# Opening and hand-over reordered, and two of the first four x tiles sent by ScalarE's queue

## The chip, the cores and the metric

The kernel runs as one program on the 8 cores of one Trainium2 chip. Each core does one of the 8 sequences of the batch, with no exchange between cores. The metric is the device time in microseconds (us) of the slowest core. Before the change it was 1095.61 us (median of 3 runs, 1094.46 to 1095.69).

A core has TensorE (PE, matmuls), VectorE (DVE), ScalarE (ACT), GpSimd (POOL) and the sync engine (SP, which here only starts transfers). All x loads, weight loads and DMA transposes run on the same 16 DMA engines, whoever starts them.

## The reference, cut to what matters

For each of the 8 sequences (2048 tokens, 1024 wide), in float32:

```python
xn = layernorm(x)                                  # no scale, no shift
K, V = split(xn @ W.T)
a = softmax(xn @ K.T + causal_mask) @ V            # xn itself is the query
x1 = x + (xn + a)
z = rails_up(rails(layernorm(x1)))                 # 4 heads x 64 rails, block diagonal, 16 -> 16 -> 64
y = x1 + gelu(z) @ w_cproj.T                       # exact gelu, z is 16384 wide
```

## The kernel before, in words

**Tiling.** A sequence is 16 tiles (`q`, `NT`) of 128 tokens. `x_t` holds them in float32, `xl_fm` the normalised tokens in bf16 with the features on the partitions. The program has three stages.

**1. Opening and values.** For each tile the chain is: load from memory (`d_x[q]`), DVE statistics (`v_norm1`), ACT's small norm operations and the normalised tile into `xlroll` (`a_norm1`, `a_norm1_out`), PE transposes (`t_norm_transpose`), a DVE copy into `xl_fm` (`v_norm_out`), and then the value matmuls (`t_values(qt, c0, c1)`, two matmuls for each of 8 chunks c of `wv_bf`). The 8 chunks are loaded by POOL's queue (`d_wv[c]`). `t_busy(n)` runs n small matmuls on a constant, whose result nobody uses, to keep PE occupied. In the sync engine's queue x tiles 4, 5 and 6 are held back until chunks 2, 4 and 6 of the weights have landed. PE transposes tile 4 only when ACT has copied out the values of tile 0 (`a_ve`, 1), and ACT does that behind its work on x tile 4.

**2. Keys and attention.** Keys, scores, row maximum, exponential, DMA transpose of the probabilities, and their product with the values (`t_prob_values`). `v_attend(q)` normalises the result and adds it to `x_t`; `v_stats` takes the statistics of the second norm, `a_norm2` and `g_norm2` make its output, the sync engine transposes it by DMA into `xl_fm` (`d_l2[q]`).

**3. Feed-forward.** 64 blocks Bk of 2 tiles j (pi = 2 Bk + j). The rails (`t_rails`) fill four PSUM banks, ACT takes them through gelu into `h`. The product with `w_cproj` is done as seven products of half size (`t_p1` to `t_p7`, four matmuls of 512 columns each) from sums and differences that DVE (`v_S1` to `v_S4`) and POOL (`g_T1` to `g_T4`) form. They accumulate in banks 0 to 3; DVE drains them (`v_drain`, `v_cpe`) into `x_t` and `U`. P6 adds to what P1 left in bank 0, and may start only when DVE has drained P1 (`v_cpe` 6 pi + 1); P3 waits in the same way for the drain of P5, P4 for that of P7.

**The hand-over** from stage 2 to stage 3 is the place of the second half of the change. DVE has in its order: T2 and T4 (they wait for the load of `whi`), attend(14), statistics of tile 14, S3, S1, S2, S4, attend(15), and then the first drain. ACT has between its gelu calls the norms of tiles 13, 14 and 15; Ln and Gelu lie in different tables, so it loads a table at each change.

Every engine works through its own order as written; nothing is scheduled at run time. What sets the time is therefore who waits for whom.

## Time and profile before

| what | us |
|---|---|
| median of 3 runs | 1095.61 |
| the profiled execution | 1095.29 |
| its span on the slowest core (core 2) | 1093.8 |
| spans of the 8 cores | 1088.3 to 1093.8 |
| PE busy in the span | 1071.1 (98%) |
| DVE busy | 786.3 (72%) |
| ACT busy | 476.2 (44%) |
| POOL busy | 437.5 (40%) |

The span runs from the first to the last instruction of a core. The profiled execution took 1.5 us more than the span of its slowest core. PE is busy nearly throughout, but busy time at the low clock counts as busy too, so the granted clock has to be read beside it.

### The profile page before, as it was taken

The numbers are of one execution on the slowest core, as the hardware profiler recorded it, in microseconds if no ns is written. First come the engines' busy times: TensorE is split into PE (matmuls) and PEld (weight loads), VectorE is DVE, ScalarE is ACT, GpSimd is POOL, SyncE is SP. The second block draws the span as 40 slices with busy tenths as digits, with TensorE's granted clock in tenths as the row PEclk, the third lists the DMA queues.
The fourth block names the chain that finished last, engine by engine and source line by source line (L and its number), as shares of the span: only waits on it lengthen the run. The fifth ranks groups of instructions, "written<-read, shape, count | busy, mean of one in ns | idle before, by whom it ended". The sixth has DMA issues, their size and how long they took to land.

```text
span 1093.8 us, 17652 instructions; the slowest of 8 cores (1088.3 to 1093.8 us)
## 1 busy us (share of the span) xinstructions
PE 1071.1 (98%) x5337; PEld 475.0 (43%) x5444; DVE 786.3 (72%) x1212; ACT 476.2 (44%) x609; POOL 437.5 (40%) x461
## 2 busy tenths in 40 slices
PE   7999999998999999999999999999999999999998
PEld 5444444443444444444444444444444444444443
DVE  3740355448888778888777878787878878888787
ACT  3813332236444444444444444444444444444442
POOL 3420011134535361616262625343443526161655
PEclk9999999999999999999999999999999999999999
DMA  9934034383540404040504132231404050404034
GB/s 193 251 59 78 13 52 75 59 128 63 88 78 1 79 1 78 1 79 1 78 2 77 17 61 34 45 49 30 70 9 78 1 78 1 78 1 78 1 125 185
DMA packets 66200, 67.47 MB, mean 62 GB/s; under 512 B 42048, under 2 KB 42304, under 8 KB 65856
## 3 DMA queue, kind: packets, MB, share of 16 engines
q0 software_dynamic: 21024, 39.86, 23.4%
q1 hardware_dynamic: 45088, 26.48, 9.7%
q8 instruction: 50, 0.82, 0.3%
q14 instruction: 38, 0.31, 0.1%
HBM read 88.08 MB, written 8.39 MB: 88 GB/s over the span
## 4 chain that ended last, share of the span: by engine, by line
PE 91%; DMA 3%; issue 2%; DVE 2%; ACT 0%; POOL 0%; POOLq 0%; DVEq 0%; SPq 0%; ACTq 0%
PE PS L593 70%; PE PS L535 5%; PE PS L478 5%; PE PS L585 4%; PE PS L561 4%; PE PS L494 3%; DMA abB<-abp 2%; DMA whi<-wcT 1%; DMA x_t<-x 1%; PE PS L460 1%; DVE x_t L804 0%; DVE U L804 0%; ACT xlroll L970 0%; DVE bnst L849 0%; PE PS L548 0%
## 5 line engine op out<-in xcount | busy, mean ns | idle before, releaser
L804 DVE TENSOR_TENSOR x_t<-PS,x_t 128x512 f32<-128x512 f32 x638 | 437.7, 687 | 163.7 <-PE PS L593 161.4
L1030 ACT ACTIVATE h<-PS 128x2048 bf16<-128x2048 f32 x128 | 240.2, 1877 | 191.7 <-PE PS L585 191.7
L593 PE MATMUL PS<-T,h 128*128 128x512 bf16 x1012 | 260.6, 380 | 1.1 <-issue 1.0
L320 POOL TENSOR_TENSOR T<-wlo 128x512 bf16<-128x512 bf16 x64 | 72.0, 1152 | 292.1 <-DVE S L842 284.3
L320 POOL TENSOR_TENSOR T<-whi,T 128x512 bf16<-128x512 bf16 x120 | 139.0, 1190 | 56.3 <-DVE S L842 54.2
L986 ACT COPY x_t<-PS 128x512 f32<-128x512 f32 x128 | 74.6, 583 | 185.8 <-PE PS L593 185.8
L593 PEld LDWEIGHTS PS<-T,h 128*128 128x128 bf16 x1020 | 94.7, 98 | 119.8 <-issue 14.0
L593 PE MATMUL PS<-T,S 128*128 128x512 bf16 x500 | 129.8, 379 | 3.1 <-DVE x_t L804 2.3
L593 PE MATMUL PS<-whi,h 128*128 128x512 bf16 x495 | 130.3, 380 | 1.4 <-DVE U L804 0.6
L593 PE MATMUL PS<-whi,S 128*128 128x512 bf16 x501 | 129.8, 379 | 1.7 <-DVE x_t L804 0.9
L593 PE MATMUL PS<-wlo,h 128*128 128x512 bf16 x491 | 128.7, 379 | 1.1
L593 PE MATMUL PS<-wlo,S 128*128 128x512 bf16 x495 | 128.7, 379 | 0.7
L982 ACT COPY PS<-x_t 128x512 f32<-128x512 f32 x128 | 75.7, 591 | 78.1 <-DVE x_t L804 78.1
L804 DVE TENSOR_TENSOR U<-PS,U 128x512 f32<-128x512 f32 x120 | 81.5, 680 | 0.6 <-PE PS L593 0.6
L320 POOL TENSOR_TENSOR wlo<-whi,wlo 128x512 bf16<-128x512 bf16 x64 | 77.8, 1244 | 7.5 <-DMA whi<-wcT 5.2
L593 PEld LDWEIGHTS PS<-T,S 128*128 128x128 bf16 x512 | 49.8, 98 | 63.8 <-issue 4.3
L593 PEld LDWEIGHTS PS<-whi,S 128*128 128x128 bf16 x512 | 48.5, 97 | 64.8 <-issue 12.6
L593 PEld LDWEIGHTS PS<-wlo,h 128*128 128x128 bf16 x512 | 50.1, 98 | 60.4
L593 PEld LDWEIGHTS PS<-wlo,S 128*128 128x128 bf16 x508 | 49.6, 98 | 59.9 <-issue 0.2
L303 POOL TENSOR_SCALAR xlroll<-x_t,rstd,nmr 128x1024 bf16<-128x1024 f32 x15 | 18.8, 1256 | 132.1 <-ACT nmr L1022 132.1
L593 PEld LDWEIGHTS PS<-whi,h 128*128 128x128 bf16 x512 | 45.0, 98 | 59.7 <-issue 14.3
L309 POOL DMA_DIRECT2D wlo<-wcT x64 | 34.8, 556 | 66.8 <-PE PS L593 64.4
(88 smaller groups left out, 974.7 us busy)
## 6 DMA issues: line engine op xcount, KB each, us to landing
wlo<-wcT POOLq DMA_DIRECT2D x64, 256.0 KB, 7.6
whi<-wcT POOLq DMA_DIRECT2D x64, 256.0 KB, 10.9
x_t<-x SPq DMA_DIRECT2D x16, 512.0 KB, 9.6
y<-x_t SPq DMA_DIRECT2D x17, 256.0 KB, 2.3
y<-x_t SPq DMA_DIRECT2D x7, 512.0 KB, 2.7
wv_bf<-wvT POOLq DMA_DIRECT2D x8, 256.0 KB, 16.1
wk_bf<-wkT POOLq DMA_DIRECT2D x8, 256.0 KB, 6.8
abA<-abp POOLq DMA_DIRECT2D x1, 1024.0 KB, 11.4
```

The source lines that it names most:

```text
L309: e.dma_start(out=wlo[u % 2][:, i, :], in_=wc_h[zc * 128:(zc + 1) * 128, :]).then_inc(d_wlo[u % 2], 16)
L320: i = e.tensor_tensor(out=out[:, z, :], in0=a[:, z, :], in1=b[:, z, :], op=ALU.subtract)
L478: i = e.matmul(PS[:, po + eh * 512: po + eh * 512 + 512], xl_fm[:, c, qt * 128:(qt + 1) * 128], wv_bf[:, c, eh * 512:(eh + 1) * 512], star ...
L494: i = e.matmul(bank(bk + kbb), wk_bf[:, c, j * 128:(j + 1) * 128], xl_fm[:, c, t0:t0 + 512], start=(c == 0), stop=(c == NCH - 1))
L535: return e.matmul(PS[:, po:po + wdt], xl_fm[:, c, q * 128:(q + 1) * 128], kf[:, c, kb * 512:kb * 512 + wdt], start=(c == 0), stop=(c == NC ...
L561: i = e.matmul(bank(4 + 2 * (q % 2) + eh), PT_of(q)[:, kt, :], vt[:, kt, eh * 512:(eh + 1) * 512], start=(kt == 0), stop=(kt == q))
L585: i = e.matmul(bank(bk + zi).rearrange("p (s t) -> p s t", s=2), railw[r0:r0 + 32, cc, hh, :], rows[r0:r0 + 32], start=True, stop=True)
L593: i = e.matmul(bank(bk), A[:, z, j * 128:(j + 1) * 128], B[:, z, :], start=(first and z == 0), stop=(z == 3), skip_group_check=True)
L804: e.tensor_tensor(out=acc, in0=bank(bk), in1=acc, op=ALU.add).then_inc(v_cpe, 1)
L982: e.copy(out=bank(3), in_=x_t[:, pi % 8, 0:512]).then_inc(a_pre, 1)
L986: e.copy(out=x_t[:, pi % 8, 0:512], in_=bank(3)).then_inc(a_out, 1)
L1030: e.activation(out=h[Bk % 2][:, R % 2, :, :, :].rearrange("p z s t -> p z (s t)"), in_=bank(bk, 4).rearrange("p (z k) -> p z k", k=512), f ...
```

## The change

It has four parts.

1. **x tiles 1 and 3** are started by ScalarE's queue, at the head of its program; the sync engine starts 0, 2 and then 4 on. Tile 4 now waits for weight chunk 1 instead of 2 (tiles 5 and 6 for 4 and 6 as before).
2. **Opening.** DVE takes the statistics of tile 2 before it copies tile 1 out. PE runs 16 filler matmuls instead of 20, then the values of tiles 0 and 1 with chunk 1, then the transposes of tile 2, then 16 more filler matmuls.
3. **First drain.** In the hand-over DVE drains P1 before attend(15).
4. **Two norms.** The statistics of tile 14 move from before S3 to behind the copy into `U`, and ACT takes the norms of tiles 14 and 15 together; two table changes go. So that this is safe, the output of tile 14 gets a buffer of its own (`xl14`), S2 of block 1 waits for tile 10's transpose instead of tile 14's, and POOL's norms of tiles 14 and 15 wait for the products of tiles up to 13 (`p_pv` 14).

```diff
--- before.py
+++ after.py
@@ -57,7 +57,7 @@
     chalf = sb("chalf", [128, 1], F32, 67392)
     cneg1 = sb("cneg1", [128, 1], F32, 67424)
     cone = sb("cone", [128, 1], F32, 67456)
-    warm = sb("warm", [128, 6], F32, 67488)
+    warm = sb("warm", [128, 4], F32, 67488)
     wk_bf = sb("wk_bf", [128, 8, 1024], BF16, 68096)
     wv_bf = sb("wv_bf", [128, 8, 1024], BF16, 84480)
 
@@ -77,6 +77,7 @@
 
 
     U = sb("U", [128, 8, 512], F32, 68096)
+    xl14 = sb("xl14", [128, 1024], BF16, 207360)
     xl15 = sb("xl15", [128, 1024], BF16, 209408)
     wlo = [sb("wlo0", [128, 4, 1024], BF16, 92672), sb("wlo1", [128, 4, 1024], BF16, 182784)]
     whi = [sb("whi0", [128, 4, 1024], BF16, 141824), sb("whi1", [128, 4, 1024], BF16, 190976)]
@@ -151,7 +152,7 @@
         return PT_last if q == 15 else PT_lo[q % 2] if q < 8 else PT_hi[q % 2]
 
     def xl2(q):
-        return xl15[:] if q == 15 else xlroll[:, q % 4, :]
+        return xl15[:] if q == 15 else xl14[:] if q == 14 else xlroll[:, q % 4, :]
 
     NP = 12
 
@@ -177,9 +178,9 @@
 
 
     def sync_program(e):
-        for q in range(NT):
+        for q in (0, 2) + tuple(range(4, NT)):
             if 4 <= q <= 6:
-                e.wait_ge(d_wv[2 * (q - 3)], 16)
+                e.wait_ge(d_wv[(1, 4, 6)[q - 4]], 16)
             e.dma_start(out=x_t[:, q, :], in_=x_h[q * 128:(q + 1) * 128, :]).then_inc(d_x[q], 16)
         for q in range(NP, NT):
             e.wait_ge(a_xl, q + 1)
@@ -298,8 +299,8 @@
         e.wait_ge(a_nm2, q + 1)
         if q >= 4:
             e.wait_ge(d_l2[q - 4], 16)
-        if q == 15:
-            e.wait_ge(p_pv, NT)
+        if q >= 14:
+            e.wait_ge(p_pv, 14)
         e.tensor_scalar(out=xl2(q), in0=x_t[:, q, :], scalar1=rstd[:, q:q + 1],
                         scalar2=nmr[:, q:q + 1], op0=ALU.mult, op1=ALU.add).then_inc(g_xl2, 1)
 
@@ -353,10 +354,11 @@
         t_norm_transpose(e, 1, 1)
         t_values(e, 0, 0, 1)
         t_values(e, 1, 0, 1)
-        t_busy(e, 20)
-        t_norm_transpose(e, 2, 0)
+        t_busy(e, 16)
         t_values(e, 0, 1, 2)
         t_values(e, 1, 1, 2)
+        t_norm_transpose(e, 2, 0)
+        t_busy(e, 16)
         t_values(e, 2, 0, 2)
         for qt in range(3):
             t_values(e, qt, 2, 3)
@@ -693,8 +695,8 @@
         v_norm1(e, 0)
         v_norm1(e, 1)
         v_norm_out(e, 0, 0)
+        v_norm1(e, 2)
         v_norm_out(e, 1, 1)
-        v_norm1(e, 2)
         v_norm1(e, 3)
         v_norm_out(e, 2, 0)
         v_norm_out(e, 3, 1)
@@ -732,7 +734,7 @@
                 v_T4(e)
             if 2 <= q <= NT:
                 v_attend(e, q - 2)
-            if 2 <= q <= NT:
+            if 2 <= q < NT:
                 e.wait_ge(v_x2, q - 1)
                 v_stats(e, q - 2, v_bn2, v_aggr2)
             if q == NT:
@@ -746,9 +748,9 @@
                 tt = pi % 8
                 if pi == 8 * NU - 1:
                     break
+                v_drain(e, pi, 1, 0, x_t[:, tt, 0:512])
                 if pi == 0:
                     v_attend(e, NT - 1)
-                v_drain(e, pi, 1, 0, x_t[:, tt, 0:512])
                 if 1 <= Bk < NB - 1 and j == 1:
                     v_S1(e, Bk + 1)
                 v_drain(e, pi, 2, 1, x_t[:, tt + 8, 512:1024])
@@ -769,6 +771,9 @@
                     v_S4(e, Bk + 1)
                 if Bk == 0 and j == 1:
                     v_S1(e, 1)
+                if pi == 0:
+                    e.wait_ge(v_x2, NT - 1)
+                    v_stats(e, NT - 2, v_bn2, v_aggr2)
                 v_drain(e, pi, 5, 1, x_t[:, tt, 512:1024])
                 if Bk == 0 and j == 1:
                     v_S2(e, 1)
@@ -829,7 +834,7 @@
         i = Bk % 2
         e.wait_ge(v_s1, Bk + 1)
         if Bk == 1:
-            e.wait_ge(d_l2[14], 16)
+            e.wait_ge(d_l2[10], 16)
         e.tensor_tensor(out=S2[i][:], in0=S1(i), in1=A11(i), op=ALU.subtract).then_inc(v_s2, 1)
 
     def v_S4(e, Bk):
@@ -883,6 +888,8 @@
 
 
     def scalar_program(e):
+        for q in (1, 3):
+            e.dma_start(out=x_t[:, q, :], in_=x_h[q * 128:(q + 1) * 128, :]).then_inc(d_x[q], 16)
         e.wait_ge(g_const, 1)
         a_table(e, AF.Ln, 0)
         for q in range(10):
@@ -920,9 +927,6 @@
         a_norm2(e, NT - 3)
         a_table(e, AF.Gelu, 2)
         a_gelu_out(e, 1, 0)
-        a_table(e, AF.Ln, 3)
-        a_norm2(e, NT - 2)
-        a_table(e, AF.Gelu, 4)
         for Bk in range(NB):
             if Bk == 0:
                 a_first_half(e, 0)
@@ -930,9 +934,10 @@
                 a_first_half_out(e, 0)
                 a_gelu_out(e, 3, 4)
                 a_first_half(e, 1)
+                a_norm2(e, NT - 2)
                 a_norm2(e, NT - 1)
                 a_first_half_out(e, 1)
-                a_table(e, AF.Gelu, 5)
+                a_table(e, AF.Gelu, 3)
                 continue
             if Bk < NB - 1:
                 a_gelu_out(e, 2 * Bk + 2, 4)
```

**Where the instructions stand.** PE at the opening, from the transposes of tile 1 (line L460, transposes from `xlroll`; L488, filler on `eye`; L478, values). Before:

```order
L460 MATMUL PS<-eye,xlroll 128x128 [waits a_xl]
L460 MATMUL PS<-eye,xlroll 128x128 x7
L478 MATMUL PS<-wv_bf,xl_fm 128x512 [waits v_lnTe,d_wv0]
L478 MATMUL PS<-wv_bf,xl_fm 128x512
L478 MATMUL PS<-wv_bf,xl_fm 128x512 [waits v_lnTe]
L478 MATMUL PS<-wv_bf,xl_fm 128x512
L488 MATMUL PS<-eye 128x128 x20
L460 MATMUL PS<-eye,xlroll 128x128 [waits a_xl,v_lnTe]
L460 MATMUL PS<-eye,xlroll 128x128 x7
L478 MATMUL PS<-wv_bf,xl_fm 128x512 [waits d_wv1]
L478 MATMUL PS<-wv_bf,xl_fm 128x512 x3
L478 MATMUL PS<-wv_bf,xl_fm 128x512 [waits v_lnTe]
```

After (the same lines are L462, L490 and L480):

```order
L462 MATMUL PS<-eye,xlroll 128x128 [waits a_xl]
L462 MATMUL PS<-eye,xlroll 128x128 x7
L480 MATMUL PS<-wv_bf,xl_fm 128x512 [waits v_lnTe,d_wv0]
L480 MATMUL PS<-wv_bf,xl_fm 128x512
L480 MATMUL PS<-wv_bf,xl_fm 128x512 [waits v_lnTe]
L480 MATMUL PS<-wv_bf,xl_fm 128x512
L490 MATMUL PS<-eye 128x128 x16
L480 MATMUL PS<-wv_bf,xl_fm 128x512 [waits d_wv1]
L480 MATMUL PS<-wv_bf,xl_fm 128x512 x3
L462 MATMUL PS<-eye,xlroll 128x128 [waits a_xl,v_lnTe]
L462 MATMUL PS<-eye,xlroll 128x128 x7
L490 MATMUL PS<-eye 128x128 x16
```

Four value matmuls have moved from behind the transposes of tile 2 to before them, and filler stands on both sides.

DVE at the opening (statistics L849 and L850, copy of the transposes L857). Before:

```order
L849 BN_STATS bnst<-x_t 128x6 [waits d_x1]
L850 BN_STATS bnst<-x_t 128x6
L852 BN_AGGR mv<-bnst 128x2 [waits v_bn]
L857 COPY xl_fm<-PS 128x8x128 [waits p_lnT] x2
L849 BN_STATS bnst<-x_t 128x6 [waits d_x2]
L850 BN_STATS bnst<-x_t 128x6
L852 BN_AGGR mv<-bnst 128x2 [waits v_bn]
L849 BN_STATS bnst<-x_t 128x6 [waits d_x3]
```

After (L854, L855, L862):

```order
L854 BN_STATS bnst<-x_t 128x6 [waits d_x1]
L855 BN_STATS bnst<-x_t 128x6
L857 BN_AGGR mv<-bnst 128x2 [waits v_bn]
L862 COPY xl_fm<-PS 128x8x128 [waits p_lnT]
L854 BN_STATS bnst<-x_t 128x6 [waits d_x2]
L855 BN_STATS bnst<-x_t 128x6
L857 BN_AGGR mv<-bnst 128x2 [waits v_bn]
L862 COPY xl_fm<-PS 128x8x128 [waits p_lnT]
```

The second copy was joined to the first (x2); now it stands behind the statistics of tile 2, which wait for `d_x2`.

DVE at the hand-over, from the reciprocal of attend(14) (L877; attend L881, S3 L820, S1 L826, S2 L833, S4 L842, drains L804, copy into `U` L765). Before:

```order
L877 RECIPROCAL rl<-rsum 128x1
L881 SCALAR_TENSOR_TENSOR x_t<-PS,rl,x_t 128x1024
L849 BN_STATS bnst<-x_t 128x6
L850 BN_STATS bnst<-x_t 128x6
L852 BN_AGGR mv<-bnst 128x2
L820 TENSOR_TENSOR S_0_97<-h_93 128x1024
L826 TENSOR_TENSOR h_93<-h_93 128x4x256
L833 TENSOR_TENSOR S_0_95<-h_93 128x1024
L842 TENSOR_TENSOR S_0_99<-h_93,S_0_95 128x1024
L877 RECIPROCAL rl<-rsum 128x1
L881 SCALAR_TENSOR_TENSOR x_t<-PS,rl,x_t 128x1024
L804 TENSOR_TENSOR x_t<-PS,x_t 128x512 x3
```

After (reciprocal L882, attend L886, S3 to S4 L825 to L847, drains L809, copy L767):

```order
L882 RECIPROCAL rl<-rsum 128x1
L886 SCALAR_TENSOR_TENSOR x_t<-PS,rl,x_t 128x1024
L825 TENSOR_TENSOR S_0_98<-h_94 128x1024
L831 TENSOR_TENSOR h_94<-h_94 128x4x256
L838 TENSOR_TENSOR S_0_96<-h_94 128x1024
L847 TENSOR_TENSOR S_0_100<-h_94,S_0_96 128x1024
L809 TENSOR_TENSOR x_t<-PS,x_t 128x512
L882 RECIPROCAL rl<-rsum 128x1
L886 SCALAR_TENSOR_TENSOR x_t<-PS,rl,x_t 128x1024
L809 TENSOR_TENSOR x_t<-PS,x_t 128x512 x2
L767 COPY U<-PS 128x512
L854 BN_STATS bnst<-x_t 128x6
```

The statistics of tile 14 are gone from before S3 and stand behind the copy into `U`; the first drain stands before attend(15).

## Rows read from the trace of the kernel before

**Rows 1.** The page, chain that ended last, share by engine.
```profile
PE 91%; DMA 3%; issue 2%; DVE 2%; ACT 0%; POOL 0%; POOLq 0%; DVEq 0%; SPq 0%; ACTq 0%
```

**Rows 2.** The cores: span and mean granted TensorE clock.
```profile
core 0: 1088.3 us, clock 0.999
core 1: 1092.4 us, clock 0.997
core 2: 1093.8 us, clock 0.998
...
core 6: 1092.9 us, clock 1.000
```

**Rows 3.** Core 2, x loads 0 to 3: issue ns, issue times; time to landing.
```profile
L183 SPq DMA_DIRECT2D x_t<-x x4: 395/418/432, 1.1 to 2.4; - x4
...
DMA to landing us min/median/max: 4.6/8.1/12.4
```

**Rows 4.** Core 2, x loads 1 and 2 alone.
```profile
L183 SPq DMA_DIRECT2D x_t<-x x2: 412/418/424, 1.5 to 2.0; - x2
...
DMA to landing us min/median/max: 6.6/8.1/9.6
```

**Rows 5.** Core 2, x load 4 alone.
```profile
L183 SPq DMA_DIRECT2D x_t<-x x1: 328/328/328, 18.0 to 18.0; - x1
...
DMA to landing us min/median/max: 8.4/8.4/8.4
```

**Rows 6.** Core 2, the 8 loads of the value weights.
```profile
L237 POOL DMA_DIRECT2D wv_bf<-wvT x8: 543/569/704, 1.7 to 5.6; - x8
...
DMA to landing us min/median/max: 10.6/16.1/22.7
```

**Rows 7.** Timeline of core 2, opening: start, duration, what, [idle before <-releaser].
```profile
13.09 0.69 DVE L857 COPY xl_fm<-PS 128x1024 bf16<-128x1024 bf16 x1 [1.79 <-PE PS L460]
13.70 0.68 DVE L849 BATCH_NORM_STATS2 bnst<-x_t 128x6 f32<-128x512 f32 x1
...
17.95 1.01 PE L460 MATMUL PS<-eye,xlroll 128*128 128x128 bf16 x8 [2.31 <-ACT xlroll L970]
...
18.75 4.35 PE L478 MATMUL PS<-wv_bf,xl_fm 128*128 128x512 bf16 x14
...
23.61 9.01 PE L478 MATMUL PS<-wv_bf,xl_fm 128*128 128x512 bf16 x41
```

**Rows 8.** Core 2, a stretch of the opening: busy by engine, PEclk, DMA share, GB/s.
```profile
18.00:21.00 3.00, 3.00 (x14) 1.60 (x15) 0.69 (x1) 1.80 (x5) 2.00 (x2) 0.50 1.07 163
```

**Rows 9.** Core 6, who waited for whom from 18 to 36 us.
```profile
PE PS L460 <- ACT vt L990: 1.2, 1, 1.2
```

**Rows 10.** Timeline of core 2, hand-over.
```profile
246.87 1.23 DVE L809 TENSOR_TENSOR T<-whi,T 128x2048 bf16<-128x2048 bf16 x1 [2.87 <-DMA whi<-wcT]
...
251.75 0.69 DVE L849 BATCH_NORM_STATS2 bnst<-x_t 128x6 f32<-128x512 f32 x1
...
253.26 0.71 DVE L820 TENSOR_TENSOR S<-h 128x1024 bf16<-128x1024 bf16 x1
...
257.37 0.69 DVE L842 TENSOR_TENSOR S<-h,S 128x1024 bf16<-128x1024 bf16 x1 [0.17 <-DVE S L833]
...
258.23 1.28 DVE L881 SCALAR_TENSOR_TENSOR x_t<-PS,rl,x_t 128x1024 f32<-128x1024 f32 x1
259.44 1.28 DVE L804 TENSOR_TENSOR x_t<-PS,x_t 128x512 f32<-128x512 f32 x2
...
260.48 1.02 PE L593 MATMUL PS<-T,S 128*128 128x512 bf16 x4 [2.26 <-DVE x_t L804]
...
267.56 1.02 PE L593 MATMUL PS<-T,S 128*128 128x512 bf16 x4
```

**Rows 11.** Core 0, PE's waits for others from 236 to 300 us.
```profile
PE PS L593 <- DVE x_t L804: 0.3, 1, 0.3
```

**Rows 12.** Core 1, the same view and stretch.
```profile
PE PS L593 <- DVE x_t L804: 1.0, 2, 0.7
```

## The prediction

> **What bounds the kernel now.** I read the chain of waits first: 91% of it is PE [rows 1]. So a change pays only where PE itself waits or runs slowly. The time is that of the slowest core, so I read the cores next: core 2 is last at 1093.8 us, then core 6 (1092.9) and core 1 (1092.4), while core 0 ends at 1088.3 [rows 2]. Cores 6 and 1 lie within 1.4 us of the last, so a gain must reach all three to count. Then the timeline of the two places that the change touches.
>
> *Opening.* On core 2 PE waits 2.31 us for the normalised tile 2, until 17.95 [rows 7]. After this idle time its granted clock is 0.50, that is 1.2 GHz instead of 2.4, from 18 to 21 us [rows 8]. The price is in the durations: 41 recorded matmuls take 9.01 us at the full clock, 0.22 each; the 14 before them took 4.35 us, where 14 x 0.22 = 3.1 would do, so 1.25 are lost, and 0.4 more on the transposes, which took 1.01. From there PE is busy; on core 6 it waits once more, 1.2 us, for ACT's copy of tile 0's values [rows 9], which ACT makes behind its work on x tile 4.
>
> *Hand-over.* On core 2 PE waits 2.26 us before P6, for the first drain [rows 10]. Core 0 waits 0.3 there [rows 11], core 1 1.0 in two waits [rows 12]. The reason for the spread is in the same rows: on core 2 T2 starts 2.87 us late, because `whi` lands late, and everything behind it on DVE moves with it.
>
> **Part 1: two queues.** The sync engine issues its first four x loads at 1.1 to 2.4 us, some 0.42 each; tile 0 lands 4.6 us after its issue, at 5.7, tile 3 12.4 after, at 14.8 [rows 3]. Tiles 1 and 2 land at 8.1 and 11.6 (1.5 + 6.6, 2.0 + 9.6) [rows 4]. With two queues tile 1 is issued 0.4 us sooner and tile 3 0.9. ACT's two issues cost it 0.8 us when it has nothing to do before the statistics of tile 0. But the bytes are the same, and tiles 0 and 1 now travel together. I take both to land at about 8, when both are through today: tile 0 2.3 us later, tile 1 unchanged. Bounds: tile 0 at 5.7 to 8.5. Likewise tiles 2 and 3 come together, between 11.6 and 14.8; I take 13.3, the middle, as they share with the weight loads in both cases.
>
> The Trainium skill (DMA: Bandwidth & Descriptors, Issuing engines are not separate DMA queues) says that starting transfers from several engines saves only the issue time, as all run on the same 16 DMA engines. The rows agree in size: 0.42 us an issue against 4.6 to 12.4 us to landing. By that rule alone this part is worth 0.4 us at most for tile 1, and the same page's round robin between queue rows (Queues, rings and completion order) would make tile 0 later, as I have it.
>
> x tile 4 is issued at 18.0 and lands at 26.4 [rows 5], because it waits for weight chunk 2. Now it waits for chunk 1, some 2 to 3 us sooner, and should land at 24 to 25. That removes core 6's wait of 1.2. It takes bytes from weight chunks 2 to 6, but the sum of what has to land before chunk 7 is unchanged, and chunk 7 lands at 28.3 (5.6 + 22.7) [rows 6]. Its first use is 10 matmuls ahead of the end of the group that ends at 32.6, at 30.5. So PE can come 2.2 us earlier before it hits chunk 7: this is the upper end of the opening's gain.
>
> **Part 2: order of the opening.** Today the statistics of tile 2 start at 13.70, right behind the copy of tile 1 (0.69) [rows 7], though x 2 lies there since 11.6. Moved ahead they start when x 2 lands, 13.3 by part 1: 0.4 us sooner only. The tile is normalised 4.0 us after their start (13.70 to 17.7), so at 17.3. The copy of tile 1 now stands behind them, 13.3 + 1.5 = 14.9, done 15.7. PE: values of tile 1 15.8 to 16.2, 16 filler matmuls (0.06 each) to 17.1, the four moved value matmuls (0.9) to 18.0, transposes of tile 2 to 18.5, filler to 19.4, and at 19.5 the first values of tile 2. Today these come after the transposes and four matmuls at the low clock (0.43 each): 18.9 + 1.7 = 20.6. That is a gain of 1.1, and 0.2 more as the clock is back already. Against it: PE's first idle time, between the 64 filler matmuls and the transposes of tile 0, grows by tile 0's 2.3 us. An idle time of 2.31 stood before the low clock at 18; the same at 12 would slow the 24 filler matmuls and cost up to 0.9. I take 0.9 for core 2 from a range of -1.5 to 2.2. Core 1 has the low clock too, core 6 has not, but gets its 1.2 of wait back, limited by chunk 7: 0.9 as well.
>
> **Parts 3 and 4: hand-over.** The statistics of tile 14 take 1.5 us (251.75 to 253.26). Without them S4 ends at 256.5 instead of 258.06. P7 ends at 258.2 (260.48 - 2.26), and P1, P5 and P7 are three products of 0.88, so P1 starts at 255.6 and is ready at 256.5. So the first drain runs at 256.6 to 257.3, and P6 can follow P7 at 258.1 without a wait: 2.3 us sooner than 260.48 [rows 10]. What is late next is attend(15), 1.28 + 0.15, and the second drain: 257.3 + 1.45 + 0.7 = 259.5 for P3, which PE reaches at 259.4. But the statistics are not gone: they stand in front of the drain of P3 now, for which P5 of the next tile waits, and those of tile 15 follow. From 256.6 on DVE has drains and copies of 0.65 (7, as 0.69 overlap by some hundredths), attend 1.45 and twice 1.5 for statistics: 9.1 us to the end of the first drain of j = 1, 265.7, and P6 of j = 1 follows at 265.9. Today it starts at 267.56. Gain 1.6 on core 2. ACT no longer stands in this path before, but takes both norms together between its copies of j = 1: one norm of 1.0 more in front of the copy-out and of gelu 4. The two table loads and the wait saved lie in time that PE didn't wait for; POOL's two norm outputs now fall on S2 and S4 of block 1, where DVE's bf16 operations took 1.5 instead of 0.7 beside POOL. I take 0.4 for both: hand-over 1.2 on core 2 and 6.
>
> On a core whose `whi` lands early nothing of this is to be had: core 0's P6 gains its 0.3, and then the statistics moved behind it bind; 1.5 us of DVE work comes into the stretch behind the first drain, and leaves it ahead of S3, where such a core has time. I take 0 for core 0, with -0.3 as the low end, and 0.3 for core 1. The upper end for core 2 is the wait of 2.26 and the 0.5 behind it, 2.8.
>
> **The sum.** Core 2: 1093.8 - 0.9 - 1.2 = 1091.7. Core 6: 1092.9 - 0.9 - 1.2 = 1090.8. Core 1: 1092.4 - 1.3 - 0.3 = 1090.8. Core 0 stays near 1088. The slowest is 1091.7; with the 1.5 us that lie around the span (1095.29 - 1093.8) **1093.2 us**. The median of the runs shown is 0.3 above the profiled execution, so this is 2.4 below it, 0.22%, hardly more than the 0.2% that I take as the least that a measurement of this kernel can tell from no change.
>
> **The rivals.**
> - *Both waits only move.* Tile 0's lateness eats the opening's gain, and in the hand-over the two statistics, ACT's 1.0 or POOL's beside DVE leave 0.5. For it: core 0, where DVE has nearly no room. Against: core 2's 2.26 are an order, not work. Time: 1095.3 - 0.5 = 1094.8.
> - *Both ends are reached.* PE arrives at chunk 7 just as it lands (2.2), and the hand-over keeps 1.6 to 2. Core 2 then ends at 1090.0, core 6 and 1 near it; time 1091.4. For it: the low clock would be gone from cores 1 and 2 altogether. Against: it needs tile 0 to land nearly as early as now.
> - *Slower: the copy of tile 1 is stuck.* On DVE it now stands behind a wait for x 2. If that lands with x 3 at 14.8, the copy ends at 17.1, tile 2 is normalised at 18.8, its first values are at 20.8, and PE has waited some 2 us for the copy, as long as before 17.95 today, so that the low clock falls on value matmuls again, which cost 1.7 there. Then the opening loses 1.5 to 2 on every core, also on those that have the full clock now; with a hand-over of 0.3 the time is 1096.8. It decides when x 2 lands after 14.3.
>
> **Chances.** Forecast 0.50, both move 0.22, both ends 0.17, slower 0.11. The forecast's own range is 1092.2 to 1094.4, of which two thirds lie under 1093.4 (0.2% below the median). Faster: 0.33 + 0.17 = 0.50; same 0.17 + 0.22 = 0.39; slower 0.11. Range for 8 in 10: 1091.2 to 1095.6, which takes in the second and third case and leaves out the slower one.
>
> **What would show it.** In the opening: x 0 and x 1 landing within a microsecond of each other near 8, statistics of tile 2 starting at 13 to 13.7, the first values of tile 2 before 20, no wait for ACT's copy on any core, chunk 7 landed before its use. In the hand-over: P6 following P7 without a wait on core 2, P6 of j = 1 some 8 us behind the first one rather than 7, a short wait before P5 or P6 of j = 1 on every core. The forecast is wrong if x 0 still lands near 5.7 (then more is gained), if x 2 lands after 14.3, or if the cores with an early `whi` lose more than 0.5 and become the slowest.

## The result, and the profile after

The kernel after takes **1093.45 us** (median of 17 runs), the kernel before, timed beside it, 1095.69 (17 runs): a ratio of **0.9979, 95% interval 0.9971 to 0.9987**. The forecast was 1093.2 in a range of 1091.2 to 1095.6. The ratios of this document compare undisturbed runs alone; in the others the cores of one die ran at a lower clock throughout. The change makes the kernel 0.21% faster, as much as forecast. The two terms of the sum didn't share it as forecast, though: within the intervals the hand-over gave all of it and the opening nothing.

The chain of the kernel after, by engine, from its page. It answers to [rows 1]:

```profile
PE 95%; DMA 2%; DVE 1%; issue 1%; POOL 0%; ACT 0%; POOLq 0%; DVEq 0%; ACTq 0%
```

The cores (span, mean granted clock), against [rows 2]:

```profile
core 0: 1090.1 us, clock 0.998
core 1: 1087.4 us, clock 1.000
core 2: 1089.0 us, clock 0.998
...
core 5: 1092.2 us, clock 0.997
core 6: 1091.2 us, clock 0.998
```

Core 2, the slowest before, is 4.8 us shorter; core 5 is the slowest now. So the slowest cores of the two traces can't be laid side by side: which core is late changes with the landing of its loads. I therefore read three marks on all eight cores: the start of the transposes of tile 3 (the end of the reordered opening), the start of the key matmuls (the first on `wk_bf`, the end of the value stage's loads), and the stretch of the hand-over, from the first to the fifth group of rails (four matmuls on `abA`; the first stands 161.3 to 162.7 us behind the keys). From the fifth group to the end the kernels take 820.5 to 822.7, whatever the change. The marks in us, mean over the cores, and the hand-over's shortest and longest, each from one profiled execution:

| kernel | tile 3 | keys | hand-over |
|---|---|---|---|
| before | 22.23 | 78.40 | 28.59 to 31.55 |
| after | 22.20 | 78.09 | 28.82 to 29.90 |

Three kernels of the experiments below have before's opening unchanged, and their keys start at 77.96, 77.89 and 77.78. So before's is 78.0 on the mean of the four, with a scatter of 0.3, and the opening's gain is zero within that. In the same three kernels tile 3 starts at 21.97, 21.90 and 21.64, so before's is 21.9 on the mean of the four.

*Opening, core 5 after.* Timeline rows: start, duration, what, idle before and its releaser.

```profile
8.48 0.69 DVE L854 BATCH_NORM_STATS2 bnst<-x_t 128x6 f32<-128x512 f32 x1 [6.54 <-DMA x_t<-x]
...
12.63 1.01 PE L462 MATMUL PS<-eye,xlroll 128*128 128x128 bf16 x8 [3.97 <-ACT xlroll L975]
...
13.43 2.77 PE L490 MATMUL PS<-eye 128*128 128x128 bf16 x24
...
13.75 0.69 DVE L862 COPY xl_fm<-PS 128x1024 bf16<-128x1024 bf16 x1 [2.18 <-PE PS L462]
14.35 0.68 DVE L854 BATCH_NORM_STATS2 bnst<-x_t 128x6 f32<-128x512 f32 x1
...
18.57 1.06 PE L490 MATMUL PS<-eye 128*128 128x128 bf16 x16
...
21.88 2.32 PE L480 MATMUL PS<-wv_bf,xl_fm 128*128 128x512 bf16 x10
```

The low clock has moved. Before, it followed the idle time of 2.31 and fell on value matmuls [rows 7, 8]; now PE stands idle for 3.97 us ahead of the transposes of tile 0, and the fall comes there, on transposes, filler and four value matmuls. It has also come to more cores: in before's execution five show it in the opening (1, 2, 3, 4 and 7), in after's seven (all but core 1). The same core by stretches (busy time by engine, PEclk, DMA share, GB/s):

```profile
14.00:17.00 3.00, 3.00 (x30) 3.00 (x29) 1.84 (x4) 1.47 (x6) 1.20 (x1) 0.50 1.10 174
18.00:21.00 3.00, 3.00 (x35) 2.16 (x36) 1.25 (x3) 1.71 (x7) 1.19 (x1) 0.95 1.04 172
```

From 14 to 17 us the granted clock is 0.50 (1.2 GHz), where core 2 before had it at 18 to 21. 24 filler matmuls take 2.77 us, where they take 1.50 on core 1, whose clock did not fall. DVE shows the other way in which a late tile 0 is passed on: the statistics of tile 2 (14.35) stand behind the copy of tile 0 (13.75), which waits for its transposes, though x 2 lies there since 13.0.

*Hand-over, core 5 after*, a core whose `whi` lands as late as core 2's did (an idle time of 3.10 before T2 against 2.87 in [rows 10]):

```profile
247.46 1.23 DVE L814 TENSOR_TENSOR T<-whi,T 128x2048 bf16<-128x2048 bf16 x1 [3.10 <-DMA whi<-wcT]
...
249.20 7.07 PE L563 MATMUL PS<-vt,PT_last 128*128 128x512 bf16 x32 [0.83 <-DMA PT_last<-P_hi]
...
252.16 1.30 DVE L825 TENSOR_TENSOR S<-h 128x1024 bf16<-128x1024 bf16 x1
...
257.40 0.68 DVE L809 TENSOR_TENSOR x_t<-PS,x_t 128x512 f32<-128x512 f32 x1
...
258.26 1.28 DVE L886 SCALAR_TENSOR_TENSOR x_t<-PS,rl,x_t 128x1024 f32<-128x1024 f32 x1
...
258.70 1.03 PE L595 MATMUL PS<-T,S 128*128 128x512 bf16 x4
...
266.52 1.02 PE L595 MATMUL PS<-T,S 128*128 128x512 bf16 x4 [0.25 <-DVE x_t L809]
```

The first drain (257.40) stands ahead of the attend (258.26), and P6 at 258.70 has no idle time before it, where it had 2.26. From the start of T2, P6 comes 13.61 us later before and 11.24 now; P6 of j = 1 comes 20.69 later before and 19.06 now.

The wait of 0.83 is one that the change does not touch: PE waits for the DMA transpose of the last tile's probabilities (`PT_last`). Cores 0, 3, 5 and 6 of after have it, 0.50 to 1.02 us, and they are the four whose hand-over takes 29.7 to 29.9; the other four take 28.8 to 29.0. Before, cores 1, 2, 4 and 6 have it, 0.56 to 0.94. On cores 3, 5 and 6 of after it is the longest wait that is left in the stretch.

### The profile page after: what moved, and what is told of

Same layout as the page of the kernel before. It is cut to its first block, busy times and chain, and to the rows that moved or that the text cites. A ratio compares the mean times of both kernels' runs of the same rounds, so it can differ in the third digit from the quotient of the medians.

```text
span 1092.2 us, 17780 instructions; the slowest of 8 cores (1087.4 to 1092.2 us)
## 1 busy us (share of the span) xinstructions
PE 1079.5 (99%) x5456; PEld 477.4 (44%) x5456; DVE 784.7 (72%) x1212; ACT 473.2 (43%) x605; POOL 438.8 (40%) x461
## 3 DMA queue, kind: packets, MB, share of 16 engines
q0 software_dynamic: 21024, 39.86, 23.5%
## 4 chain that ended last, share of the span: by engine, by line
PE 95%; DMA 2%; DVE 1%; issue 1%; POOL 0%; ACT 0%; POOLq 0%; DVEq 0%; ACTq 0%
PE PS L595 71%; PE PS L537 5%; PE PS L480 5%; PE PS L496 5%; PE PS L587 4%; PE PS L563 4%; DMA whi<-wcT 1%; DMA x_t<-x 1%; PE PS L462 1%; PE PS L490 0%; DVE x_t L809 0%; DVE bnst L854 0%; DVE h L831 0%; DVE bnst L855 0%; PE PS L550 0%
## 5 line engine op out<-in xcount | busy, mean ns | idle before, releaser
L809 DVE TENSOR_TENSOR x_t<-PS,x_t 128x512 f32<-128x512 f32 x638 | 437.7, 687 | 162.7 <-PE PS L595 160.3
L595 PE MATMUL PS<-wlo,h 128*128 128x512 bf16 x512 | 131.4, 379 | 0.0
L809 DVE TENSOR_TENSOR U<-PS,U 128x512 f32<-128x512 f32 x120 | 81.6, 680 | 0.6 <-PE PS L595 0.6
```

Of the source, the lines that this page charges most:

```text
L595: i = e.matmul(bank(bk), A[:, z, j * 128:(j + 1) * 128], B[:, z, :], start=(first and z == 0), stop=(z == 3), skip_group_check=True)
L809: e.tensor_tensor(out=acc, in0=bank(bk), in1=acc, op=ALU.add).then_inc(v_cpe, 1)
```

## The experiments

The theory after the comparison: (a) the hand-over's two parts give the gain, and only on cores with a late `whi`; (b) in the opening the new order gains and the second queue gives it back, since tile 0 lands later. The rival: the opening gains and the hand-over's gain is lost again on the cores that were early. Times are medians, each with its ratio to before and the 95% interval.

### The halves of the change

**handover**: the kernel before with parts 3 and 4. **opening**: the kernel before with parts 1 and 2.

The first has of the change, on DVE, these edits and the rest of part 4:

```diff
@@ -732,7 +734,7 @@
-            if 2 <= q <= NT:
+            if 2 <= q < NT:
...
@@ -746,9 +748,9 @@
+                v_drain(e, pi, 1, 0, x_t[:, tt, 0:512])
                 if pi == 0:
                     v_attend(e, NT - 1)
-                v_drain(e, pi, 1, 0, x_t[:, tt, 0:512])
```

The second has of it these and the rest of parts 1 and 2:

```diff
@@ -177,9 +178,9 @@
-        for q in range(NT):
+        for q in (0, 2) + tuple(range(4, NT)):
...
@@ -693,8 +695,8 @@
+        v_norm1(e, 2)
         v_norm_out(e, 1, 1)
-        v_norm1(e, 2)
```

> The kernel before with parts 3 and 4 alone (first drain before attend(15), statistics of tile 14 moved, norms of tiles 14 and 15 together); the opening is that of before. Theory: most of the gain of the change is here, and only on cores whose whi lands late: from R0 (rails of block 0 first start) to R4 these take 29.7 to 29.9 us instead of 31.3 to 31.6, the others 28.8 as before. Since the slowest core is often a late one, the time falls by 1.3 to 2.0, to 1093.7 to 1094.3. Rival (the opening gives the gain, the hand-over's waits only move): within 0.5 of before, 1095.2 or more.

> The kernel before with parts 1 and 2 alone (two queues, tile 4 released by chunk 1, new order of the opening); the hand-over is that of before. Theory: keys start 0.3 us sooner on the mean of the cores (78.1 instead of 78.4) with the same spread, so the time falls by 0 to 0.6, to 1095.0 to 1095.6; late-whi cores keep the wait of 2.2 before P6. Rival: the opening gives 1 us or more, 1094.6 or less.

Measured: **handover** 1093.33, 0.9985 (0.9974 to 0.9996); **opening** 1095.68, 0.9998 (0.9988 to 1.0008). The hand-over alone has the gain, the opening alone is no change; by its median `handover` lies 0.4 below the range that I had given it. The rival is out. The keys of `opening` start at 77.98 on the mean, like before's 78.0.

### The opening in its parts

**order_only**: the kernel before with part 2. **queues_only**: the kernel before with x tiles 1 and 3 on ScalarE's queue, all else as before. **one_queue**: the kernel after with these two loads back on the sync engine. `one_queue` against after (`queues_only` does the reverse to before):

```diff
-        for q in (0, 2) + tuple(range(4, NT)):
+        for q in range(NT):
...
-        for q in (1, 3):
-            e.dma_start(out=x_t[:, q, :], in_=x_h[q * 128:(q + 1) * 128, :]).then_inc(d_x[q], 16)
         e.wait_ge(g_const, 1)
```

> The changed kernel with x tiles 1 and 3 back in the sync engine's queue (0 to 3 in order, the rest as changed). Theory: tile 0 lands at about 5.7 again instead of 6.6 to 8.4, PE's first transposes start near 10 instead of 11.6, without the low clock behind them, and x 2 lands at 11.6, so tile 2 is normalised by 16 and its first values come by 18; keys start 0.7 to 1.5 sooner than changed, until chunk 7 binds, and the time is 1092.2 to 1092.9, under the changed kernel. Rival (the second queue is what brings the early tiles in time): keys start later than with two queues, and the time is 1093.9 or more.

> The kernel before with x tiles 1 and 3 sent by ScalarE's queue and nothing else (tiles 4 to 6 released as before, order of PE and DVE as before). Theory: tiles 0 and 1 land together at 6.6 to 8.5 instead of 5 and 8, PE idles 3 to 5 us before its first transposes, the low clock follows, and keys start 0.5 to 1.5 later than before on the mean of the cores (78.9 to 79.9 instead of 78.4); the time is 1096.0 to 1097.3. Rival (the second queue helps, and the new order spoils it): keys start by 78.4 or sooner, the time is 1095.5 or less.

> The kernel before with part 2 alone (statistics of tile 2 ahead of the copy of tile 1; PE's four value matmuls ahead of the transposes of tile 2, filler 16 and 16); one queue, tiles 4 to 6 released as before, hand-over as before. Theory: the new order is worth 1.0 to 1.6 us of the opening by itself, and the second queue took that back: keys start at 76.5 to 77.2 on the mean of the cores (before 78.0 over four profiles), less where ACT's copy of tile 0's values waits for x tile 4; the time is 1094.3 to 1095.2, as the hand-over of before is unchanged. Rival (the release of tile 4 by chunk 1 is what gained in the kernel with one queue): keys start at 77.7 or later, time 1095.5.

Measured: **one_queue** 1093.13, 0.9976 (0.9965 to 0.9987); **queues_only** 1098.16, **1.0024** (1.0015 to 1.0033); **order_only** 1094.91, 0.9991 (0.9982 to 1.0000). The marks, means over the cores:

| kernel | queue | order | tile 4's gate | tile 3 | keys |
|---|---|---|---|---|---|
| before | one | old | chunk 2 | 22.23 | 78.40 (78.0 with the other three) |
| queues_only | two | old | chunk 2 | 24.66 | 80.42 |
| order_only | one | new | chunk 2 | 20.04 | 77.35 |
| one_queue | one | new | chunk 1 | 20.18 | 76.84 |
| opening | two | new | chunk 1 | 22.18 | 77.98 |

The second queue makes tile 3 later by 2.4 us under the old order and by 2.0 under the new; the new order brings 2.2 with one queue (the 2.4 becomes 2.7 and the 2.2 becomes 1.9 if before is taken at 21.9, the mean of four). The two cancel. The direction was as expected in all three runs, the sizes not: `queues_only` loses more than the 1096.0 to 1097.3 that I gave it, and `one_queue` stays above its 1092.2 to 1092.9. At the keys the second queue costs 2.4 us under the old order (80.42 against 78.0) and 1.25 under the new (78.09 of after against 76.84). The rows of the theory, core 5 of `one_queue`:

```profile
5.63 0.69 DVE L854 BATCH_NORM_STATS2 bnst<-x_t 128x6 f32<-128x512 f32 x1 [3.68 <-DMA x_t<-x]
...
9.78 0.61 PE L462 MATMUL PS<-eye,xlroll 128*128 128x128 bf16 x8 [1.71 <-ACT xlroll L973]
10.22 1.50 PE L490 MATMUL PS<-eye 128*128 128x128 bf16 x24
...
17.70 2.32 PE L480 MATMUL PS<-wv_bf,xl_fm 128*128 128x512 bf16 x10
```

The only edit against the kernel after is the queue. Tile 0 is there at 5.63 and not 8.48, PE is idle 1.71 and not 3.97, the filler takes 1.50 and not 2.77, and the first values of tile 2 start at 17.70, not 21.88. Core 5 of `queues_only` has the same late start with the old order, and then the old wait of 2.31 as well:

```profile
12.11 0.87 PE L460 MATMUL PS<-eye,xlroll 128*128 128x128 bf16 x8 [4.70 <-ACT xlroll L972]
12.78 2.77 PE L488 MATMUL PS<-eye 128*128 128x128 bf16 x24
...
21.09 0.61 PE L460 MATMUL PS<-eye,xlroll 128*128 128x128 bf16 x8 [2.31 <-ACT xlroll L972]
```

Part of what the order wins is not kept to the keys: 2.2 us at tile 3 become 0.7 there. PE, now earlier, waits for what it didn't wait for before. Core 2 of `order_only`:

```profile
27.72 2.32 PE L479 MATMUL PS<-wv_bf,xl_fm 128*128 128x512 bf16 x10 [0.46 <-DMA wv_bf<-wvT]
31.46 0.61 PE L461 MATMUL PS<-eye,xlroll 128*128 128x128 bf16 x8 [1.43 <-ACT vt L991]
```

The first wait is for a weight chunk, the second for ACT's copy of tile 0's values, which stands behind x tile 4. Seven cores have the second, of 0.4 to 1.8 us. With tile 4 released by chunk 1 (`one_queue`) it is gone and the keys come 0.5 earlier still, at 76.84. Yet `one_queue` is not measurably faster than the kernel after (0.9976 against 0.9979, with intervals that overlap). The mean gained 1.25 us at the keys, but in the profiled execution the slowest core is core 2, and its keys start at 79.44. It waits further on, behind late x tiles:

```profile
51.94 0.69 DVE L854 BATCH_NORM_STATS2 bnst<-x_t 128x6 f32<-128x512 f32 x1 [1.27 <-DMA x_t<-x]
...
53.45 0.67 DVE L862 COPY xl_fm<-PS 128x1024 bf16<-128x1024 bf16 x1
...
54.38 1.89 PE L480 MATMUL PS<-wv_bf,xl_fm 128*128 128x512 bf16 x8 [1.98 <-DVE xl_fm L862]
```

The copy is put down as the releaser, but DVE stood behind a wait for an x tile before it. An earlier opening has run into the loads of the middle.

### The clock alone

**filler**: the kernel after with 48 more filler matmuls ahead of the transposes of tile 0.

```diff
-        t_busy(e, 64)
+        t_busy(e, 112)
```

> The changed kernel with 112 instead of 64 filler matmuls at the start (2.7 us more of them), which fill most of the 3 to 5 us that PE idles before tile 0. Theory: the low clock behind that idle time costs 24 filler and 8 transposes at half speed, 1.8 us, of which 1 to 1.5 reach the first values of tile 2 on the cores that have it; without it keys start 0.5 to 1.2 sooner, the time is 1092.4 to 1093.0. Rival (x tiles and DVE set the pace there, not PE): keys start as changed, the time is within 0.3 of the changed kernel.

Measured: 1092.18, 0.9972 (0.9962 to 0.9982), by the median 1.3 less than the kernel after, though the intervals overlap. Tile 3 starts at 21.98 on the mean (22.20 without) and the keys at 77.75, 0.34 sooner, less than the 0.5 to 1.2 expected. But this mean mixes two groups of cores. Core 3, and then core 5:

```profile
12.88 0.61 PE L462 MATMUL PS<-eye,xlroll 128*128 128x128 bf16 x8 [1.57 <-ACT xlroll L975]
13.32 1.50 PE L490 MATMUL PS<-eye 128*128 128x128 bf16 x24
```

```profile
12.69 1.01 PE L462 MATMUL PS<-eye,xlroll 128*128 128x128 bf16 x8 [2.60 <-ACT xlroll L975]
```

Cores 0, 5 and 7 still stand idle for 2.2 to 2.6 us ahead of tile 0's transposes and still have the low clock behind it; on the other five the filler takes 1.50. Counted from the start of tile 0's statistics, the keys start 69.5 to 69.8 us later on the five and 70.5 to 70.6 on the three (in the kernel after 70.35 to 71.3 on its seven cores with the low clock). So the low clock costs a core about 1 us at the keys.

That splits the price of the second queue under the new order. The statistics of tile 0 start at 7.47 on the mean of the five, as late as the 7.48 of all cores of after (5.36 in `one_queue`), and their keys at 77.05: 1.0 sooner than after's 78.09, and 0.2 later than `one_queue`'s 76.84. At the keys the low clock is thus most of the 1.25; of the late tile 0 itself little is left there, as without it other loads bind. At tile 3 the two are about even: the five start at 21.26, 0.9 before after's mean and 1.1 behind `one_queue`'s. This compares groups of cores, with one profiled execution of each kernel. Under the old order the 2.4 at the keys are mainly the lateness, as the low clock is there on five cores with one queue too: the keys follow the statistics of tile 0 by 73.0 us in before and 72.9 in `queues_only`.

### The hand-over in its parts

**drain_only**: the kernel before with part 3. **norms_only**: the kernel before with part 4. `drain_only` against before (`norms_only` is `handover` without this edit):

```diff
+                v_drain(e, pi, 1, 0, x_t[:, tt, 0:512])
                 if pi == 0:
                     v_attend(e, NT - 1)
-                v_drain(e, pi, 1, 0, x_t[:, tt, 0:512])
```

> The kernel before with the first drain put before attend(15) and nothing else. Theory: the drain is 1.45 us earlier, so P6 starts up to 1.4 sooner on a core with a late whi, but DVE's sum of work up to the first drain of j = 1 is the same and DVE had no idle time there on such a core, so from R0 to R4 at most 0.5 is left of it: 30.8 to 31.5 on a core whose whi is 2.9 or more late, 28.6 to 28.9 on an early one; time 1095.2 to 1095.8. Rival (the drain is the cure and the moved statistics add nothing): R0 to R4 falls to 29.9 on late cores and the time to 1093.9 or less.

> The kernel before with part 4 alone (statistics of tile 14 behind the copy into U, norms of tiles 14 and 15 together, their buffers and waits), the first drain behind attend(15) as before. Theory: 1.5 us leave the chain from whi to the first drain, so this carries most of the hand-over's gain: R0 to R4 of 30.0 to 30.4 on late cores, 28.8 to 29.0 on early ones; time 1093.6 to 1094.6. Rival: without the drain ahead of attend(15) nothing is gained, R0 to R4 stays at 31.3 on late cores and the time at 1095.5.

Measured: **drain_only** 1093.48, 0.9983 (0.9974 to 0.9991); **norms_only** 1093.82, 0.9983 (0.9974 to 0.9991). The first is a miss: I expected next to nothing from the drain alone. The places in the trace, from the start of T2 on a core with late `whi`, each from one core:

| kernel, core | idle before T2 | to P6 | to P6 of j = 1 |
|---|---|---|---|
| before, 2 | 2.87 | 13.61 | 20.69 |
| drain_only, 0 | 3.12 | 12.14 | 19.98 |
| norms_only, 5 | 3.41 | 12.44 | 19.52 |
| after, 5 | 3.10 | 11.24 | 19.06 |

Here the parts do add to within 0.3: 0.7 and 1.2 at P6 of j = 1, 1.6 together. What is late in `drain_only`, core 0:

```profile
257.73 1.02 PE L593 MATMUL PS<-T,S 128*128 128x512 bf16 x4 [0.70 <-DVE x_t L804]
...
259.40 0.40 PE L585 MATMUL PS<-xl_fm,abA 32*128 32x512 bf16 x4 [0.65 <-DVE x_t L881]
```

And in `norms_only`, core 5, the drain behind the attend still makes PE wait, 1.14 us:

```profile
259.44 1.02 PE L594 MATMUL PS<-T,S 128*128 128x512 bf16 x4 [1.14 <-DVE x_t L808]
```

The whole stretch, first to fifth rails group, on late, middle and early cores: before 31.3 to 31.6, 29.8, 28.6 to 29.0; drain_only 30.8, 29.2 to 29.5, 28.6; norms_only 30.2 to 30.6, 29.2, 28.3; both together (`handover` and after) 29.6 to 30.1 late, 29.9 middle and 28.8 early. So an early core loses 0.25 to 0.5 by the two parts together against one of them, and a middle core 0.4 to 0.7, of which 0.1 to 0.5 is a longer wait for `PT_last`. Against before only a late core gains, 1.2 to 2.0.

The 0.7 us on the late core explain about a third of the 1.9 by which (0.9983) `drain_only` is faster than before. The wait before P6 has a second price, which before's own trace doesn't show. In the profiled executions of the kernels with the old hand-over (before, `opening`, `order_only`, `queues_only`) nine cores wait for 2.1 to 2.3 us before P6, and on three of them the low clock follows. Core 7 of `opening`, P6 and then the stretch from 260 to 264:

```profile
260.73 1.86 PE L594 MATMUL PS<-T,S 128*128 128x512 bf16 x4 [2.17 <-DVE x_t L805]
```

```profile
260.00:264.00 4.00, 3.27 (x11) 0.92 (x12) 2.35 (x4) 1.34 (x2) 0.00 (x0) 0.59 0.00 0
```

The granted clock is 0.59 there, and P6 takes 1.86 where it took 1.02 [rows 10]. Core 7 of `order_only` and core 1 of `queues_only` show the same. On the three, P6 of j = 1 comes 22.2 to 22.3 us behind the start of T2, on the other six 20.7: the low clock costs 1.6 more, and each of the three is the slowest core of its execution. With part 3 alone the wait is 0.7 to 0.9, with part 4 alone 1.0 to 1.1, with both it is gone, and no core of these kernels' traces has the low clock there.

The timed runs agree. Counted over all their cores, with the same opening, the mean granted clock of a core is 0.997 or less on 105 of 528 cores of before, on 2 of 88 of `drain_only`, on none of 88 of `norms_only` and on 4 of 88 of `handover`. So a wait of over 2 us before P6 costs a late core itself and at times 1.6 more, and each part alone takes it under that length. This is enough for the 1.9, but that the low means of the timed runs come from this stretch is inferred: they have no traces. How much the landing of the loads adds by scatter stays **open**.

### Towards a faster kernel

**one_queue_filler**: `one_queue` with 88 filler matmuls instead of 64 ahead of tile 0. **late_wk**: that, with the loads of the key weights moved behind later x tiles. **late_wk_norms**: that, with the first drain behind attend(15) again (so without part 3). `late_wk` against `one_queue_filler`:

```diff
-            if 4 <= q < 4 + NCH:
-                c = q - 4
+            if 7 <= q < 7 + NCH:
+                c = q - 7
```

> The changed kernel with x tiles 1 and 3 back in the sync engine's queue, and 88 instead of 64 filler matmuls at the start (1.35 us more), which leave under 1 us of idle time before the first transposes. Theory: the low clock is gone from all cores, and what is left is the landing of the weight chunks and of the late x tiles; keys start at 76.6 on the mean instead of 76.8, and the time is 1092.0 to 1092.8, the best so far or equal to the kernel with two queues and more filler (1092.2). Rival (the tail is set by a core whose later x tiles come late, as core 2 of the kernel with one queue): no gain, 1093.1 or more.

> The changed kernel with x tiles 1 and 3 in the sync engine's queue, 88 filler matmuls at the start, and the 8 loads of the key weights started behind tiles 7 to 14 instead of 4 to 11. Theory: with the early opening some cores wait 1 to 2 us at 48 to 54 us for x tiles 9 to 12, which share the DMA engines with these loads; started three tiles later they leave x its bandwidth, these waits go, and no core's keys start after 77.6 (two of eight were past 78.5); time 1090.9 to 1092.0, the best kernel. Rival: the key weights now land after PE needs them, or x is late for another reason: 1092.5 or more.

> The kernel with late key weights (one queue, 88 fillers), and the first drain behind attend(15) again, so that of the hand-over only the moved statistics and norms are left. Theory from the stretch R0 to R4: early-whi cores take 28.3 instead of 28.8, late ones 30.2 to 30.6 instead of 29.7 to 30.1, so the time hangs on how many cores are late; with a tie expected, within 0.4 of the kernel with late key weights. Rival: late cores decide, 0.5 or more slower.

Measured: **one_queue_filler** 1092.76, 0.9973 (0.9962 to 0.9985); **late_wk 1091.32, 0.9956 (0.9943 to 0.9969)**; **late_wk_norms** 1092.60, 0.9963 (0.9951 to 0.9975). The keys of `one_queue_filler` start at 77.16 on the mean, where I expected 76.6 (`one_queue` 76.84): tile 3 starts 0.4 sooner than in `one_queue`, and nothing of it reaches the keys. Cores 0, 2 and 6 still wait 1.0 to 1.7 us behind late x tiles 9 to 12. With the key weights out of their way (`late_wk`) no core has these waits, and the keys start at 76.66 on the mean and at 78.01 at the latest, against 77.16 and 79.27; I had expected none after 77.6. The hand-over takes 28.8 on all eight cores, but so it does in `one_queue_filler` and `filler`: in these three executions no core waits more than 1.7 us for `whi`, and none for `PT_last`. `late_wk` has the lowest time of this study, from five runs; its interval lies below after's and overlaps those of `one_queue_filler`, `filler` and `late_wk_norms`. One new wait has come; PE's waits on its core 5, from 60 to 80 us (total, times, longest):

```profile
PE PS L480 <- DMA xl_fm<-xlroll: 1.7, 2, 0.9
```

These are the DMA transposes of tiles 12 to 15. In `late_wk_norms` the same wait takes 2.1 on core 7, with 1.2 more for the load of `abB`:

```profile
PE PS L480 <- DMA xl_fm<-xlroll: 2.1, 1, 2.1
PE PS L550 <- DMA abB<-abp: 1.2, 1, 1.2
```

Its early cores need 28.29 in the hand-over, 0.5 less than `late_wk`'s, as expected. Its median is 1.3 higher, where I expected 0.4 at most, but the intervals of the two kernels overlap: which is better is not resolved.

## Why the prediction was right, and where it was not

*The sum.* 1093.2 against 1093.45. It was -0.9 for the opening and -1.2 for the hand-over; measured are -0.2 for `opening` (0.9998, from -1.3 to 0.9) and -1.6 for `handover` (0.9985, from -0.4 to -2.8), against -2.3 for both (0.9979, from -1.4 to -3.2). The total is as forecast, because what the opening term had too much the hand-over term had too little, or the measured halves fall short of the whole by their scatter; their intervals allow both. So the agreement to 0.3 us is in part luck.

*Part 1, landings.* x 0 and x 1 land together, as forecast, at 8.4 and 8.6 on core 5, but at 6.6 and 6.8 on core 1; x 2 and x 3 at 13.0 and 13.2 on core 5, 11.2 and 11.9 on core 1 (before 5.7, 8.1, 11.6 and 14.8 [rows 3, 4]). I had 8 and 13.3, so the slow cores' figures. Tile 4 lands at 23.5 to 24.7, as forecast, and the wait for ACT's copy [rows 9] is gone on every core. The Trainium skill (DMA: Bandwidth & Descriptors, Issuing engines are not separate DMA queues) says that loads started by several engines share the same 16 DMA engines and interleave. The trace agrees, on core 5 8.4 and 8.6 where one queue has 5.6 and 8.1. Its worth of at most the issue time, 0.4 us, is here a loss: `queues_only` is 0.24% slower, since the order of arrival mattered and not the sum.

*Part 1, price: the step that failed.* "An idle time of 2.31 stood before the low clock at 18; the same at 12 would slow the 24 filler matmuls and cost up to 0.9. I take 0.9 for core 2 from a range of -1.5 to 2.2." The mechanism was named, its size in the sum was not. The gain that this stood against came out: 1.3 forecast, 1.2 measured at the keys (0.7 by the order, 0.5 by tile 4's gate). By taking 0.9 net I charged only 0.4 of the price, on core 1 nothing; it is 1.25 at the keys under the new order and 2.0 at tile 3, and so the opening's net is 0 where I had 0.9, though inside my range. Two steps are in it. The low clock, "up to 0.9", costs about 1.0 at the keys, and on seven of the eight cores. And I let the statistics of tile 2 start when x 2 lands; it landed at 11.2 to 13.0, but they stand behind DVE's copy of tile 0, which waits for the transposes of the late tile 0, and so start at 14.35 on core 5 (12.09 on core 1). "The first values of tile 2 before 20" was 21.88 on core 5.

*Part 2, order.* Its own worth was sized low at the place and about right at the end: 1.1 to 1.3 forecast, 1.9 to 2.2 measured at tile 3, 0.7 left at the keys, 0.5 more with the gate of tile 4. The bound by chunk 7 that I named as the upper end was hardly met in the kernel after (a wait of 0.17 on core 1). Without the second queue waits for chunk 2 or 7 and for later x tiles do come.

*Parts 3 and 4.* The places came as forecast on a late core. Forecast for P6 was 2.3 sooner, measured 2.37 from T2; for P6 of j = 1 1.6, measured 1.63; "P6 following P7 without a wait", so it is; "a short wait before P5 or P6 of j = 1", 0.25. After the 0.4 for ACT and POOL I had 1.2 for the stretch; core 2 before took 31.27, core 5 after 29.87, so 1.4. The 0 for an early core with -0.3 as its low end is a loss of 0.2: 28.6 before, 28.8 after. The sum put nothing on a low clock behind the wait before P6; where it comes it costs 1.6, and it is gone with the wait.

*The rivals.* "Both waits only move" was half true: it holds for the opening, through tile 0's lateness as it said and the low clock behind it, and not for the hand-over. "The copy of tile 1 is stuck" did not come, as x 2 landed by 13.0 on every core. "Both ends are reached" would have needed an early tile 0, which `one_queue` has; and then other loads bind.

*The slowest core.* I worked the sum on core 2. It gained 4.8 and was no longer last: 1.4 by earlier keys, 0.6 from the keys to the first rails, 2.3 in the hand-over, where its `whi` wait shrank from 2.87 to 0.76, and 0.5 behind it. Core 5's `whi` wait was 0 in before and is 3.10 after. Of each two neighbouring cores (0/1, 2/3 and so on) the one that issues its `whi` load later waits longer, in the executions of before and after. Before, cores 2 and 3 issue at 235.3 and 234.2 and wait 2.87 and 0.58. How far apart the two issue doesn't order the waits: cores 6 and 7 of after issue 0.7 apart and the later waits 1.66, cores 4 and 5 issue 1.9 apart and the later waits 3.10. That the two share something on the way to memory is argued from this, not shown. The forecast held because some core is late in the traces of before and after alike, and the hand-over's price for a late core fell, not because core 2 became faster.

## What to carry to other kernels

A transfer that work waits for first should not share its time with the next one: starting both at once from two queues made tile 0's statistics 2.1 us later on the mean of the cores (7.48 against 5.38), while tile 1 landed at 8.6 on one core and 6.8 on another, against 8.1. A wait of PE can cost more than its own length, as the low clock may follow it; look for it on all cores, as it comes on some only. Where eight cores run the same program, compare marks on all of them and the price of each kind of lateness; the slowest core of one trace need not be the slowest of the next, and of a gain of 1.25 us on the mean of a mark (`one_queue`) the time showed 0.3, which the noise hides. When an opening gets faster, look at once at which loads were issued for the old pace, and move the ones that are needed late (here the key weights) behind those that are needed soon.

## What the runs showed of the hardware that I had not expected

The price of the second queue for one load: x tile 0 is there at 8.48 on core 5 with two loads of 512 KB started at 1.1 us, at 5.63 with one. The waits for one load (`whi`) differ from 0 to 3.9 us between cores that run the same program (3.86 on core 5 of `order_only`), and go with the order of issue within neighbouring cores. The low clock came behind waits of 2.09, 2.17 and 2.29 us before P6 and did not come behind six others of 2.10 to 2.32. Nearly the same idle time did and did not bring the low clock: core 1 of after stood idle for 3.09 us and ran its eight transposes of tile 0 in 0.61, core 7 for 3.08 and took 1.01. Core 1 of after:

```profile
10.77 0.61 PE L462 MATMUL PS<-eye,xlroll 128*128 128x128 bf16 x8 [3.09 <-ACT xlroll L975]
```

Core 7 of after:

```profile
11.42 1.01 PE L462 MATMUL PS<-eye,xlroll 128*128 128x128 bf16 x8 [3.08 <-ACT xlroll L975]
```
